# Reloading each part of x one part behind its store: two residual depthwise convolutions on one core

## The chip, the cores and the metric

The kernel runs on 1 core of one Trainium2 chip. The metric is device time in microseconds (us) of one execution, the median of several runs. Profile rows come from one profiled execution.

## The reference

The input x has the shape (32, 384, 56, 56) in float32. Two residual layers are applied one after the other. Each group-normalises x (32 groups of 12 channels, the mean and variance taken over channels, rows and columns of one image), runs a depthwise convolution and adds the result to x.

```python
# layer 0: position term, circular column filter over all 56 rows, bias
x = x + _L0_conv_ref(_gn(x), L0_conv_pe, L0_conv_weight, L0_conv_bias)
# layer 1: 3x3 depthwise filter, padding 1
x = x + _L1_conv_ref(_gn(x), L1_conv_k)
```

## The kernel before

**Units.** The work is cut into 64 units: 32 groups of 12 channels times 2 halves of 16 images. A unit lives in one of six SBUF buffers `X[u % 6]` (rows of the image on partitions, even columns on the lower 64 and odd columns on the upper 64). It is loaded from HBM, normalised into one of three buffers XN, convolved by TensorE (layer 0), added to X in place by VectorE, normalised again, convolved (layer 1), added in place again, and stored from the same buffer.

**Phases.** Every engine runs through phases v, each of 12 steps i, one per channel. In phase v TensorE does the layer 0 matmuls of unit v (L410) and, 30 channels behind (`LAG`), the layer 1 matmuls (L377 centre tap, L385 near neighbours, L393 far neighbours). Small matmuls for the statistics and for the constant rows of the filters stand in the same TensorE queue; `column_sums` (L461, L464) is the first reader of a freshly loaded layer 0 weight tile W0, at step 9 of every second phase. VectorE adds layer 0 (L319) and layer 1 (L328) results and computes a part of the statistics (L275, `bn_stats`). The first `bn_stats` of a unit waits until all six parts of its x have landed; it stands in VectorE's queue among the adds, ahead of those that free the PSUM banks for TensorE. L281 sums the gain row and runs once in each phase.

**SyncE's order.** All x, output and weight transfers are issued by SyncE from one list written out by hand. A unit is moved in six parts of two channels (448 KB each). For each part the loop does:

```python
for u in range(UNITS):
    for p in range(PARTS):
        if p == GAIN_PART and exists(u + 2):
            move_gain(u + 2)
        store(u, p)
        reload(PARTS * u + p - RELOAD_LAG)
        if u % 2 == 1 and p == 3 and (u + 5) // 2 < NGROUP:
            reload_w0((u + 5) // 2)
        if u % 2 == 0 and p == 3 and u // 2 + 2 < NGROUP:
            place_rows(u // 2 + 2)
    # after an odd unit: load_w1 (1008 KB)
```

`store(u, p)` (DMA at L192) waits until layer 1's sum of that part is in X. `reload(part)` waits until the store of `part` has landed and then loads the same part of unit u + 6 into the freed place (DMA at L180). `reload_w0` (L184) loads 354 KB of layer 0 filters and `load_w1` (L187) 1008 KB of layer 1 filters, each once in two units; `move_gain` (L217) moves a row of X into GAIN; `place_rows` is four small DMAs (L210). SyncE works strictly in this order: while it waits for a store to land, nothing behind that wait is issued.

In the texts below, S0 to S5 are the stores of the six parts of a unit, L0 to L5 the reloads of the same parts, and a dash (S0') marks the next unit.

Of the kernel before, what the change touches and what calls it, by code (L numbers as in the profile page):

```python
# [26 lines left out]

LAG = 30
GAIN_PART = 2
RELOAD_LAG = 2  # L30
ACT_STATS = 7
STAT_PARTS = (0, 1, 3, 6, 9)
EARLY_STATS = (4, 4, 4, 2, 4)
# [23 lines left out]
def residual_convs(nc, x_h, w0_h, w1_h, marks_h, out_h):  # L57
    with ExitStack() as ctx:
# [118 lines left out]
        def _(sp):  # L177
# [8 lines left out]
            def load_w1(g):  # L186
                sp.dma_start(W1[g % 2][:], w1_h[g]).then_inc(w1_loaded[g % 2], 16)  # L187

            def store(u, p):
                sp.wait_ge(x2_done, PAIRS * u + (p + 1) * CP // 2)  # L190
                here = slice(p * CP, (p + 1) * CP)
                sp.dma_start(out_h[u, :, p * CP * N:(p + 1) * CP * N],  # L192
                             X[u % NX][:, here].rearrange("p c b v -> p (c b v)")).then_inc(x_stored[u % NX][p], 16)

            def reload(part):
                u, p = part // PARTS, part % PARTS
                if part >= 0 and exists(u + NX):
                    sp.wait_ge(x_stored[u % NX][p], 16 * (u // NX + 1))
                    load_x(u + NX, p)
# [41 lines left out]
# [7 lines that stand above are left out]
# [3 lines left out]
                if u % 2 == 1 and u // 2 + 2 < NGROUP:  # L251
                    for s in range(2):
                        sp.wait_ge(conv1_done[s], CG * (u + 1))
                    load_w1(u // 2 + 2)
            for part in range(PARTS * UNITS - RELOAD_LAG, PARTS * UNITS):
                reload(part)
# [475 lines left out]
```

## Time and profile before

| | us |
|---|---|
| median of 3 runs | 1303.46 |
| lowest and highest run | 1303.13, 1307.39 |
| the profiled execution | 1307.42 |
| its span, first to last instruction | 1305.6 |
| mean granted TensorE clock, share of full speed | 0.995 |

The profiled execution is 3.96 us above the median. Its span leaves out 1.8 us that lie around the first and the last instruction. All sums over the trace belong to this execution.

### The profile page before, as it was taken

Reading aid. Unit: us, or ns where it says so; the run is one execution under the profiler, and the core shown is the slowest. Engines: PE = TensorE matmul, PEld = TensorE weight load, DVE = VectorE, ACT = ScalarE, POOL = GpSimd, SP = SyncE. Lnnn points to the kernel's source line nnn. Section 1 sums busy time; section 2 is a strip of 40 time slices with the busy share of each in tenths; the row PEclk is TensorE's granted clock in tenths of the full one; section 3 lists DMA queues with packets and bytes.
Section 4 is the critical chain, followed back from the end, with each engine's and each line's share of the span. In section 5 each row is a group of like instructions: output and inputs, shape, how many; then the busy total and the mean of one; then the engine's idle time right before and its main releaser. Section 6 shows DMA issues by size and latency. Waiting matters only on the chain.

```text
span 1305.6 us, 42473 instructions
## 1 busy us (share of the span) xinstructions
PE 1261.4 (97%) x15104; PEld 751.3 (58%) x15104; DVE 1146.1 (88%) x1889; ACT 1142.8 (88%) x4676; POOL 1096.1 (84%) x1910
## 2 busy tenths in 40 slices
PE   3699999999999999999999999999999999999998
PEld 1245665655665565665565556556555656656665
DVE  6689998998998998999899999999999999989853
ACT  4589999999999999999999999999999999999740
POOL 1489889888988988988898898898889889889942
PEclk9899999999999999999999999999999999999999
DMA  9369999999999999999999999999999999998533
GB/s 370 143 217 326 322 318 324 335 338 318 327 318 327 334 333 323 329 322 328 324 327 334 328 332 318 333 316 339 337 331 325 317 334 327 329 328 315 190 144 156
DMA packets 123363, 402.74 MB, mean 308 GB/s; under 512 B 14992, under 2 KB 16656, under 8 KB 123152
## 3 DMA queue, kind: packets, MB, share of 16 engines
q1 hardware_dynamic: 123104, 400.02, 87.1%
q8 instruction: 120, 1.97, 0.6%
q14 instruction: 91, 0.75, 0.2%
q10 hardware_dynamic: 48, 0.01, 0.0%
HBM read 220.88 MB, written 176.16 MB: 304 GB/s over the span
## 4 chain that ended last, share of the span: by engine, by line
PE 88%; DMA 5%; DVE 4%; issue 1%; ACT 1%; SPq 1%; POOL 0%; DVEq 0%; POOLq 0%
PE conv L385 24%; PE conv L410 20%; PE conv L393 20%; PE conv L377 20%; DMA X<-x 4%; DVE ST L275 1%; DVE X L328 1%; DVE X L319 1%; PE sums L477 1%; DMA W<-w 1%; ACT SKIP L539 1%; SPq L180 0%; PE sums L427 0%; PE sums L445 0%; PE sums L425 0%
## 5 line engine op out<-in xcount | busy, mean ns | idle before, releaser
L663 POOL TENSOR_SCALAR XN<-X,NEG,SCALE 128x336 f32<-128x336 f32 x1776 | 1074.7, 634 | 69.1 <-PE conv L393 68.7
L385 PE MATMUL conv<-XN,W 64*56 64x448 f32 x3072 | 741.0, 540 | 0.0
L410 PE MATMUL conv<-XN,W 64*57 64x448 f32 x3072 | 727.9, 544 | 11.6 <-POOL XN L663 6.1
L377 PE MATMUL conv<-XN,W 64*56 64x448 f32 x3072 | 724.2, 540 | 2.5 <-DVE X L328 1.9
L393 PE MATMUL conv<-XN,W 64*56 64x432 f32 x3072 | 715.5, 527 | 0.0
L328 DVE TENSOR_TENSOR X<-conv,X 128x896 f32<-128x896 f32 x384 | 418.3, 1089 | 87.5 <-PE conv L393 81.1
L539 ACT ACTIVATE SKIP<-X 128x336 bf16<-128x336 f32 x1024 | 478.1, 470 | 0.0
L319 DVE TENSOR_TENSOR X<-conv,X 128x448 f32<-128x448 f32 (+1 forms) x512 | 429.6, 847 | 28.2 <-PE conv L410 21.1
L385 PEld LDWEIGHTS conv<-XN,W 64*56 64x56 f32 x3072 | 231.8, 127 | 115.2 <-issue 26.9
L393 PEld LDWEIGHTS conv<-XN,W 64*56 64x56 f32 x3072 | 233.1, 126 | 100.3 <-issue 25.3
L275 DVE BATCH_NORM_STATS2 ST<-X 128x6 f32<-128x336 f32 x593 | 265.9, 496 | 20.8 <-DMA X<-x 20.8
L410 PEld LDWEIGHTS conv<-XN,W 64*57 64x57 f32 x3072 | 211.5, 129 | 108.9 <-issue 74.6
L377 PEld LDWEIGHTS conv<-XN,W 64*56 64x56 f32 x3072 | 201.3, 126 | 81.9 <-issue 56.9
L535 ACT ACTIVATE SKIP<-X 128x336 bf16<-128x336 f32 x431 | 201.7, 468 | 4.3 <-DMA X<-x 4.3
L536 ACT ACTIVATE SKIP<-X 128x336 bf16<-128x336 f32 x431 | 201.6, 468 | 0.0
L539 ACT ACTIVATION_READ_ACCUMULATOR SKIP<-X 128x1 f32 x1024 | 194.1, 190 | 0.0
L574 ACT ACTIVATE XN<-X,SHIFT,SCALE 128x336 f32<-128x336 f32 x262 | 159.4, 658 | 9.5 <-POOL SHIFT L659 7.9
L659 POOL TENSOR_TENSOR SHIFT<-NEG,SCALE 128x2 f32<-128x2 f32 (+1 forms) x128 | 26.0, 203 | 115.6 <-DVE SCALE L301 106.1
L536 ACT ACTIVATION_READ_ACCUMULATOR SKIP<-X 128x1 f32 x431 | 80.7, 187 | 0.0
L535 ACT ACTIVATION_READ_ACCUMULATOR SKIP<-X 128x1 f32 x431 | 80.7, 187 | 0.0
L558 ACT ACTIVATE NEG<-sums 128x16 f32<-128x16 f32 x128 | 22.9, 179 | 42.4 <-PE sums L450 27.5
L545 ACT ACTIVATE ST<-ST 128x18 f32<-128x18 f32 (+1 forms) x64 | 15.0, 235 | 38.3 <-DVE ST L275 38.3
(44 smaller groups left out, 579.5 us busy)
## 6 DMA issues: line engine op xcount, KB each, us to landing
X<-x SPq DMA_DIRECT2D x384, 448.0 KB, 5.6
out<-X SPq DMA_DIRECT2D x384, 448.0 KB, 4.4
W<-w SPq DMA_DIRECT2D x32, 1008.0 KB, 8.8
W<-w SPq DMA_DIRECT2D x32, 354.0 KB, 6.7
GAIN<-X SPq DMA_DIRECT2D x64, 42.0 KB
W<-ROWS SPq DMA_DIRECT2D x124, 1.3 KB
MARKS<-marks SPq DMA_DIRECT2D x1, 86.0 KB, 2.0
W<-ROWS ACTq DMA_DIRECT2D x4, 1.3 KB
```

Of the source, the lines that this page charges most:

```text
L275: last = nc.vector.bn_stats(ST0[u % 2][:, b].rearrange("p a s -> p (a s)"), X[u % NX][:, :, b, :])
L319: nc.vector.tensor_tensor(x, conv0[:, n % 3 + 1 - channels:n % 3 + 1, 0:N], x, ALU.add).then_inc(x1_done, 1)
L328: nc.vector.tensor_tensor(x, conv1[pair % 2][:, :, 0:N], x, ALU.add).then_inc(x2_done, 1)
L377: nc.tensor.matmul(conv1[q // 2 % 2][LIVE[s], q % 2, 0:N], W1[u // 2 % 2][PART[s], c, 1, :], normalised(1, u)[PART[s], c].rearrange("p b v ...
L385: nc.tensor.matmul(conv1[q // 2 % 2][LIVE[s], q % 2, 0:N], W1[u // 2 % 2][PART[1 - s], c, 2 - 2 * s, :], normalised(1, u)[PART[1 - s], c]. ...
L393: nc.tensor.matmul(bank[:, :, 1 - s:V - s], W1[u // 2 % 2][PART[1 - s], c, 2 * s, :], normalised(1, u)[PART[1 - s], c, :, s:V - 1 + s], st ...
L410: nc.tensor.matmul(conv0[WIDE[s], n % 3, 0:N], W0[u // 2 % 2][PART[s], c, 1:OUT + 1], normalised(0, u)[PART[s], c].rearrange("p b v -> p ( ...
L535: nc.scalar.activation(skip(), x, ACT.Square, accum_out=st[:, b, 0, 0:1])
L536: nc.scalar.activation(skip(), x, ACT.Copy, scale=1.0 / HALF, accum_out=st[:, b, 0, 1:2]).then_inc(act_images, 1)
L539: nc.scalar.activation(skip(), x, ACT.Square, accum_out=ST1[u % 2][:, b:b + 1]).then_inc(act_images, 1)
L574: last = nc.scalar.activation(normalised(l, u)[:, :, b, :], X[u % NX][:, :, b, :], ACT.Identity, bias=SHIFT[l][u % 2][:, at:at + 1], scale ...
L663: last = nc.gpsimd.tensor_scalar(normalised(l, u)[:, :, b, :], X[u % NX][:, :, b, :], negative_mean(l, u)[:, b:b + 1], SCALE[l][u % 2][:, ...
```

## The change

One constant is changed. The reload that follows the store of part p is now that of the part stored just before it, not of the one before that. The first reload comes one part sooner; the order of everything else in SyncE's list stays.

```diff
-RELOAD_LAG = 2
+RELOAD_LAG = 1
```

The order around an odd unit's end, before: S4 L2 S5 L3 W1 S0' L4 S1' L5 gain S2' L0'. After: S4 L3 S5 L4 W1 S0' L5 S1' L0' gain S2' L1'. Each L still waits for its own S to land.

## Rows read from the trace of the kernel before

**Rows 1.** The page: busy time, share of the span and instructions of each engine.
```profile
PE 1261.4 (97%) x15104; PEld 751.3 (58%) x15104; DVE 1146.1 (88%) x1889; ACT 1142.8 (88%) x4676; POOL 1096.1 (84%) x1910
```

**Rows 2.** Stretches: length, busy us per engine, granted clock, DMA share, GB/s.
```profile
400.00:600.00 200.00, 199.50 (x2460) 118.62 (x2452) 184.13 (x303) 187.53 (x773) 178.18 (x311) 1.00 0.94 327
...
1120.50:1130.00 9.50, 9.50 (x128) 4.59 (x124) 8.02 (x15) 8.86 (x39) 9.28 (x17) 1.00 1.00 383
```

**Rows 3.** Timeline of VectorE: L281, once in each phase; start, duration.
```profile
116.53 0.59 DVE L281 TENSOR_REDUCE NEG<-GAIN 24x16 f32<-24x448 f32 x1
...
923.73 0.59 DVE L281 TENSOR_REDUCE NEG<-GAIN 24x16 f32<-24x448 f32 x1
...
961.86 0.59 DVE L281 TENSOR_REDUCE NEG<-GAIN 24x16 f32<-24x448 f32 x1
...
1153.35 0.59 DVE L281 TENSOR_REDUCE NEG<-GAIN 24x16 f32<-24x448 f32 x1
...
1192.37 0.59 DVE L281 TENSOR_REDUCE NEG<-GAIN 24x16 f32<-24x448 f32 x1
```

**Rows 4.** Waits of VectorE and of TensorE's weight loads, 100 to 1200 us: total, times, longest.
```profile
DVE ST L275 <- DMA X<-x: 12.0, 16, 1.3
...
PEld sums L461 <- DMA W<-w: 0.9, 4, 0.3
```

**Rows 5.** Timeline, VectorE then TensorE: one late x load and what follows.
```profile
1167.73 0.51 DVE L275 BATCH_NORM_STATS2 ST<-X 128x6 f32<-128x336 f32 x1 [1.19 <-DMA X<-x]
...
1169.67 0.59 PE L377 MATMUL conv<-XN,W 64*56 64x448 f32 x2 [0.40 <-DVE X L328]
```

**Rows 6.** Timeline of SyncE's issues, 1142 to 1165 us.
```profile
1145.69 0.34 SPq L192 DMA_DIRECT2D out<-X  x1
...
1146.61 0.55 SPq L184 DMA_DIRECT2D W<-w  x1
...
1152.10 0.34 SPq L192 DMA_DIRECT2D out<-X  x1
...
1153.02 0.78 SPq L187 DMA_DIRECT2D W<-w  x1
1155.06 0.34 SPq L192 DMA_DIRECT2D out<-X  x1
...
1158.89 0.34 SPq L192 DMA_DIRECT2D out<-X  x1
1159.28 0.51 SPq L180 DMA_DIRECT2D X<-x  x1
1160.47 0.56 SPq L217 DMA_DIRECT2D GAIN<-X  x1
1162.08 0.34 SPq L192 DMA_DIRECT2D out<-X  x1
1164.38 0.33 SPq L180 DMA_DIRECT2D X<-x  x1
```

**Rows 7.** Time to landing, 100 to 1200 us: stores L192, then W0 L184.
```profile
DMA to landing us min/median/max: 2.8/4.7/9.3
...
DMA to landing us min/median/max: 5.2/6.7/7.8
```

**Rows 8.** Time to landing of three transfers, issued at 1142.74, 1155.06 and 1159.28 us.
```profile
DMA to landing us min/median/max: 3.8/3.8/3.8
...
DMA to landing us min/median/max: 9.3/9.3/9.3
...
DMA to landing us min/median/max: 8.4/8.4/8.4
```

**Rows 9.** Waits of SyncE, 100 to 1200 us.
```profile
SPq L192 <- DVE X L328: 557.2, 314, 3.0
SPq L180 <- DMA out<-X: 37.3, 41, 1.9
```

**Rows 10.** Timeline of TensorE: the first reader of a reloaded W0.
```profile
1154.55 0.26 PE L461 MATMUL sums<-W,MARKS 64*57 64x12 f32 x4
```

## The prediction

> **What bounds the kernel now.** I read the page first, for busy time by engine [rows 1]: TensorE is busy 97% of the span, the next engine 88%. The stretches say whether that holds throughout [rows 2]: in 400 to 600 us TensorE is busy 199.50 of 200.00 us at the full clock, while the DMA engines are busy 94% at 327 GB/s. So the middle is paced by TensorE, and its idle time is almost nothing. But busy time of pipelined matmuls hides short delays, so the question is how long the same work takes from one pair of units to the next. L281 runs once in each phase on VectorE [rows 3] and serves as a clock. From 923.73 to 961.86 us, two phases, it is 38.13 us; from 1153.35 to 1192.37 us the same work takes 39.02 us. Over all 29 readings of every second L281, from 116.53 to 1192.37 us, 28 pairs take 1075.84 us. The undisturbed pair is 38.12 us, and 28 of those are 1067.36 us. The difference, 8.48 us, is all that the middle can lose.
>
> What makes a long pair long? The waits [rows 4] show VectorE's statistics waiting for x 16 times, 12.0 us in all. Laid beside the pairs, each of the 15 pairs that is over by more than 0.02 us holds one of these waits (the sixteenth, of 0.16 us, costs its pair 0.01), and the nine large excesses (0.60 to 1.01 us) stand with waits of 0.79 to 1.30 us. The timeline [rows 5] shows how it gets to TensorE: the statistics start 1.19 us late at 1167.73, the layer 1 add behind them is late too, and TensorE stands for 0.40 us on it. So late x loads cost this execution up to 8.48 us.
>
> Which load is late? SyncE's issues [rows 6]: the x load that lands last is L5 of an odd unit, issued at 1159.28, 8.4 us to landing [rows 8], that is 1167.68. It stands in the queue behind the 1008 KB of W1 (1153.02), S0' (1155.06) and S1' (1158.89). In the same place one period earlier, 1120.50 to 1130.00 us, the DMA engines move 383 GB/s at a share of 1.00 [rows 2], against 327 on average: a backlog left by W1 is being worked off, and L5 is at its end.
>
> **The change, part by part.** Nothing is added or removed: 384 stores and 384 loads of 448 KB as before. Two things move.
>
> *L5 moves ahead of S1'.* It is issued once S5 has landed. S5 is issued at 1152.10 [rows 6] and takes some 4.3 to 5.7 us, so L5 goes out at 1156.4 to 1157.8 in place of 1159.28, and one store fewer is ahead of it. In a full queue only the bytes ahead count: 448 KB are 459 thousand bytes, at 383 GB/s 1.2 us, at 327 GB/s 1.4 us [rows 2]. If the queue had run dry, the earlier issue would count, 1.5 to 2.9 us. The gain in landing is thus 1.2 to 2.9 us. The longest wait is 1.3 us [rows 4], so all 16 waits go, or all but a tenth of one. That takes off 8.48 us: 1307.42 - 8.48 = 1298.94 us. At the other bound, a saturated queue in which the place of one transfer buys nothing, it takes off 0.
>
> *Each reload now waits for a younger store.* Before, a reload waited for a store two intervals old, and SyncE waited only 41 times, 37.3 us [rows 9]. A store lands after 2.8 to 9.3 us, median 4.7 [rows 7], and the next one follows 3.20 us later on average ((1197.91 - 103.10) / 342). So nearly every reload will now make SyncE wait, by 1.1 to 1.2 us after the next store is out (4.7 - 3.20 - 0.4 for the store's own issue). SyncE can afford it: it idles 557.2 us waiting for VectorE's sums [rows 9], in 314 pieces of 1.8 us. What counts is what is queued behind each wait:
>
> - The next store: not due for 1.8 us, free unless the store lands over some 5.5 us after issue.
> - W1 behind L4: later by about 1.4 us. Its first reader comes more than a phase later; free.
> - The gain move behind L0'. L0' needs S0', which takes 9.3 us here (landed 1164.36) [rows 8]. The gain move goes from 1160.47 to about 1164.8, S2' from 1162.08 to about 1165.4. The next L281, its reader, comes a phase after 1153.35, at about 1172.4, 7.6 us after the new issue; the 42 KB fit in there even behind two stores, so free. If they did not, VectorE would be late as with a late x. The delay of S2' is 3.3 us, and it must be gone before the next W0.
> - W0 behind L2. This one has little cover. W0 is issued at 1146.61, takes 6.7 us at the median and 7.8 at most [rows 7], and is read at 1154.55 [rows 10], 8.86 us after S3 (8.85 in other periods; the weight load comes 0.3 us sooner). This one lands at 1153.71 after 7.1 us. Over the 29 W0 loads of the middle, from the one issued at 109.90 to that at 1185.63, the cover between landing and reading is 0.34 to 3.02 us; the five smallest are 0.34, 0.42, 0.53, 0.56 and 0.84. Four of them already touch the weight loads, 0.9 us in all [rows 4]. A W0 that lands too late stops TensorE directly.
>
> How much later will W0 be? Before, it goes out 0.92 us after S3. After, L2 waits until S2 has landed: in [rows 6, 8] S2, issued at 1142.74, lands after 3.8 us at 1146.54, 0.85 us after S3; L2 and W0 follow within 0.5 us, so W0 goes out at 1147.04, +0.43. I did the same for all 29. S2 lands 0.44 to 2.17 us after S3, and the delay of W0 is that plus 0.5 minus 0.92. Setting each delay against its own cover (less 0.3), eight periods exceed it: 0.38, 0.20, 1.04, 0.70, 0.74, 0.73, 0.76 and 0.01 us, 4.56 us in all. That is the dear end: the issue delay comes through in full. The cheap end is 0: W0 stands behind S3 and L2 as it stood behind S3 and L1, and where the queue is full, its landing is set by the bytes ahead, which are the same. The share of 94% says mostly full, the launch of a burst every 3.2 us says not always. I take the middle, 2.3 us.
>
> Does the 3.3 us delay of S2' reach the next W0? SyncE late issues store, wait, load, store at once. With a store landing in 4.7 us and 0.45 us for an issue, a part then takes about (4.7 + 0.45) / 2 = 2.6 us instead of 3.2, so 0.6 us is won back per part. Walking it from S2' of [rows 6]: S3' 0.7 late, S4' 2.6 late by the four row DMAs (before it was 1.8), S0'' 1.2 late, S1'' on time. I take 0 for the carry. If the stores land 1 us slower than I assume, some of it survives.
>
> *Sum:* 1307.42 - 8.48 + 2.3 = 1301.2 us, in terms of the profiled execution. This lies 3.96 us above the median run. If its surplus is a fixed cost of being profiled, the median would go to 1297.3; if it is more of the same late loads, the floor of 1298.94 stays and the median has less to win. One of the three plain runs took 1307.39, so the surplus occurs without a profile too, which speaks for the second; I weigh it 3 to 1 and get 1300.2 us, 3.3 under the median. A measurement of this kernel can tell about 0.3%, 3.9 us, from no change; 1300.2 is just inside.
>
> **The rivals.**
>
> *A. Nothing to win.* The backlog behind W1 is worked off at the same time whatever the order, L5 lands within 0.3 us of where it did, or the W0 stalls take all that the x waits give. For it: the share of 1.00 at 383 GB/s in that stretch [rows 2]. Against: one store less is ahead of L5. 1303.5 us.
>
> *B. SyncE's wait becomes the new stall (slower).* The lateness of S2' behind the wait for S0', or stores that take longer because a load now stands nearer to them, reaches W0. With all 29 W0 loads 0.5 us later still than the dear end, the same sum over the covers is 9.86 us, with 1 us more 18.97: 1298.94 + 9.86 = 1308.8 us and 1298.94 + 18.97 = 1317.9 us. It decides from about 0.4 us of carried delay, where the sum passes 8.4 (4.5 to make up what is won against the median, and 3.9 more). For it: stores of up to 9.3 us [rows 7] and a cover as small as 0.34. Against: 557.2 us of idle time on SyncE [rows 9]. The same direction is what the Trainium skill's rule asks one to expect (DMA: Bandwidth & Descriptors, Rules for kernel authors): issue a transfer early and wait on its semaphore late, so that its fixed cost is overlapped. By that rule moving the wait up to one store interval is a loss, at least the dear end, 1303.5 us or more; the trace supports it so far as stores outlast the interval of 3.20 us.
>
> *C. The wins come whole.* The surplus of the profiled execution is fixed and W0 is covered: 1303.46 - 8.48 = 1295.0 us. For it: 0.92 us between S3 and W0 leaves a queue of 0.9 MB ahead of W0. Against: the run of 1307.39.
>
> **How the numbers follow.** Forecast (waits gone, W0 costs 0 to 4.6, so 1297 to 1303.5): 0.47, of which 0.21 is faster by over 0.3%. A: 0.17. B: 0.26, nearly all slower. C: 0.10, faster. Faster 0.31, same 0.44, slower 0.25. The range reaches from C's 1295.0 to a little beyond B's first price, 1310; beyond lie the dear part of B and a tail below.
>
> **What would show it.** After the change the waits of SyncE on landing stores should rise from 41 to some 300, near 400 us (329 of 342 stores in the middle outlast the next interval). VectorE's 16 waits for x should be 0 to 2, and L281's pairs should stay near 38.12 us; L5 of [rows 6] should be issued 1.5 to 2.9 us after S0' and not 4.2. The W0 issue should be 1.0 to 2.7 us after S3, and the wait of L461 on W should be 1 to 5 us. I am wrong if x is still waited for, if W0 goes out more than 3 us after S3, or if S2' stays over 3 us late through S3''. A rise in the landing times of stores by 1 us or more at the same 327 GB/s would be the first sign of B.

## The result: 8% slower

| | median us | runs | ratio to before, 95% interval |
|---|---|---|---|
| before | 1304.39 | 1303.13 to 1307.39 (4) | |
| the change | 1412.51 | 1408.21 to 1417.67 (4) | 1.0827 [1.0793, 1.0861] |

The forecast was 1300.2 us in a range of 1295.0 to 1310.0. The time went the other way, and far outside the range.

The first part of the page after, then the stretch of 400 to 600 us; the rows of before are [rows 1] and [rows 2].

```profile
PE 1291.9 (92%) x15104; PEld 756.7 (54%) x15104; DVE 1151.6 (82%) x1889; ACT 1145.9 (81%) x4676; POOL 1101.7 (78%) x1910
```

```profile
400.00:600.00 200.00, 188.78 (x2276) 110.09 (x2273) 169.60 (x278) 172.83 (x713) 165.21 (x287) 0.97 0.92 304
```

TensorE, which idled 0.50 us in this stretch, now idles 11.22, and the DMA engines move 304 GB/s instead of 327. No engine is busy throughout, so none of them sets the pace by its own work. L281 again serves as a clock. Its first and last reading of the 28 pairs of units that [rows 3] measured:

```profile
116.26 0.59 DVE L281 TENSOR_REDUCE NEG<-GAIN 24x16 f32<-24x448 f32 x1
...
1286.63 0.59 DVE L281 TENSOR_REDUCE NEG<-GAIN 24x16 f32<-24x448 f32 x1
```

They take 1170.37 us, 41.80 per pair. Against the undisturbed 38.12 the middle loses 103.0 us, where it lost 8.5 before. So 94.5 of the 100.8 us between the two profiled executions (1408.21 - 1307.42) are lost in the middle. The waits from 100 to 1200 us, SyncE's first (of before: [rows 9]), then those of TensorE's weight loads and of VectorE ([rows 4]):

```profile
SPq L180 <- DMA out<-X: 611.7, 287, 6.4
SPq L192 <- DVE X L328: 64.1, 67, 3.1
...
PEld sums L461 <- DMA W<-w: 79.9, 25, 5.2
...
DVE ST L275 <- DMA X<-x: 5.1, 6, 1.6
```

SyncE has changed from an engine that waits for VectorE's sums (557.2 us) into one that waits for stores to land (611.7 us). TensorE's weight loads wait for W0 25 times, in nearly every second phase. This is SyncE's list on a stretch with one W0 load:

```profile
1108.89 0.33 SPq L180 DMA_DIRECT2D X<-x  x1
1109.27 0.43 SPq L192 DMA_DIRECT2D out<-X  x1
1111.04 0.33 SPq L180 DMA_DIRECT2D X<-x  x1
1111.47 0.59 SPq L217 DMA_DIRECT2D GAIN<-X  x1
1112.11 0.41 SPq L192 DMA_DIRECT2D out<-X  x1
1113.99 0.33 SPq L180 DMA_DIRECT2D X<-x  x1
1114.37 0.81 SPq L192 DMA_DIRECT2D out<-X  x1
1117.95 0.33 SPq L180 DMA_DIRECT2D X<-x  x1
1118.38 0.38 SPq L184 DMA_DIRECT2D W<-w  x1
```

L180 is a reload, L192 a store, L217 the gain move and L184 the W0 load. Nearly every store here goes out some 0.4 us behind a reload, as soon as SyncE is let go, so it was due before. From 200 to 1200 us, 222 of 286 stores go out within 0.75 us of the issue before them (the row DMAs aside); before it was 1 of 312. SyncE seldom catches up. The stores themselves take longer. Their time to landing from 100 to 1200 us ([rows 7] for before, median 4.7):

```profile
DMA to landing us min/median/max: 2.9/6.0/9.6
```

The means are 5.9 us here and 5.0 before.

W0 goes out at 1118.38, 4.01 us after S3 (1114.37). Over all 27 W0 loads of the middle it is 2.3 to 4.7 us, median 3.1; in before it was 0.92. S3 itself is late as well. What this does on TensorE:

```profile
1123.85 0.28 PE L461 MATMUL sums<-W,MARKS 64*57 64x12 f32 x4 [1.72 <-DMA W<-w]
```

### The profile page after: what moved, and what is told of

Read it like the earlier page. It is cut to its first block, busy times and chain, and to the rows that moved or that the text cites. A ratio compares the mean times of both kernels' runs of the same rounds, so it can differ in the third digit from the quotient of the medians.

```text
span 1406.4 us, 42473 instructions
## 1 busy us (share of the span) xinstructions
PE 1291.9 (92%) x15104; PEld 756.7 (54%) x15104; DVE 1151.6 (82%) x1889; ACT 1145.9 (81%) x4676; POOL 1101.7 (78%) x1910
## 4 chain that ended last, share of the span: by engine, by line
PE 58%; DMA 32%; SPq 4%; DVE 2%; issue 2%; POOL 2%; ACT 0%; DVEq 0%; POOLq 0%
DMA out<-X 19%; PE conv L385 16%; PE conv L393 14%; PE conv L410 13%; PE conv L377 11%; DMA W<-w 11%; SPq L210 2%; DMA X<-x 2%; SPq L180 2%; POOL XN L663 2%; PE sums L477 1%; DVE ST L275 1%; DVE X L328 1%; DVE X L319 1%; SPq L217 1%
## 5 line engine op out<-in xcount | busy, mean ns | idle before, releaser
L410 PE MATMUL conv<-XN,W 64*57 64x448 f32 x3072 | 742.1, 553 | 12.4 <-DVE X L319 6.2
L385 PE MATMUL conv<-XN,W 64*56 64x448 f32 x3072 | 750.9, 549 | 0.0
L377 PE MATMUL conv<-XN,W 64*56 64x448 f32 x3072 | 736.2, 548 | 2.2 <-DVE X L328 1.1
L393 PE MATMUL conv<-XN,W 64*56 64x432 f32 x3072 | 727.0, 536 | 0.0
L393 PEld LDWEIGHTS conv<-XN,W 64*56 64x56 f32 x3072 | 231.5, 129 | 108.1 <-issue 29.9
L410 PEld LDWEIGHTS conv<-XN,W 64*57 64x57 f32 x3072 | 214.7, 131 | 113.2 <-issue 75.7
L584 ACT ACTIVATE W<-sums 128x12 f32<-128x12 f32 x32 | 6.1, 192 | 109.9 <-PE sums L453 103.3
L461 PE MATMUL sums<-W,MARKS 64*57 64x12 f32 x128 | 9.6, 219 | 75.2 <-DMA W<-w 75.0
```

The lines of the kernel that those rows point to most:

```text
L377: nc.tensor.matmul(conv1[q // 2 % 2][LIVE[s], q % 2, 0:N], W1[u // 2 % 2][PART[s], c, 1, :], normalised(1, u)[PART[s], c].rearrange("p b v ...
L385: nc.tensor.matmul(conv1[q // 2 % 2][LIVE[s], q % 2, 0:N], W1[u // 2 % 2][PART[1 - s], c, 2 - 2 * s, :], normalised(1, u)[PART[1 - s], c]. ...
L393: nc.tensor.matmul(bank[:, :, 1 - s:V - s], W1[u // 2 % 2][PART[1 - s], c, 2 * s, :], normalised(1, u)[PART[1 - s], c, :, s:V - 1 + s], st ...
L410: nc.tensor.matmul(conv0[WIDE[s], n % 3, 0:N], W0[u // 2 % 2][PART[s], c, 1:OUT + 1], normalised(0, u)[PART[s], c].rearrange("p b v -> p ( ...
```

## The experiments

Each was timed beside the kernel before on the same chip, whose median was 1303.2 to 1304.6 us.

**Place of W0, under the change.**

```diff
+                    if u % 2 == 1 and p == 2 and (u + 5) // 2 < NGROUP:
+                        reload_w0((u + 5) // 2)
                     store(u, p)
...
-                    if u % 2 == 1 and p == 3 and (u + 5) // 2 < NGROUP:
-                        reload_w0((u + 5) // 2)
```

> The change, with the W0 load issued ahead of S2 (right behind the gain move) and not behind S3 and L2. In the changed kernel TensorE's matmuls and weight loads wait for W0 in every second phase, up to 5.2 us at a time. Theory 'place of W0': the young waits cost only because W0 is queued behind them; with W0 issued two list places sooner the 16 late x loads and the W0 stall both go, and the time is 1299 to 1315 us. Rival 'closed loop': with one store in flight at a wait, SyncE, the store's landing (median 6.0 us after the change) and the reload form a loop that takes about 3.5 us per part (41.8 us per 12 parts) against the 3.18 us that TensorE needs; moving one transfer only hands the stall to the next one (x loads, gain or stores), and the time stays at 1370 to 1415 us.

Measured: 1417.62 us, ratio 1.0872 [1.0851, 1.0894]. The largest waits of this kernel on VectorE and on TensorE, 100 to 1200 us:

```profile
DVE ST L275 <- DMA X<-x: 99.2, 42, 4.2
...
PE conv L377 <- DVE X L328: 64.6, 34, 3.7
```

The W0 stall is gone and the time is not. The late x loads have taken its place. Stores go out every 3.54 us, in the change every 3.49. W0 was a victim, not the cause. What stands is the closed loop: a store must land before SyncE issues the reload and the next store, and that next store's landing is waited for in turn.

**The wait without the order.**

```diff
+                    young, q = (part + 1) // PARTS, (part + 1) % PARTS
                     sp.wait_ge(x_stored[u % NX][p], 16 * (u // NX + 1))
+                    sp.wait_ge(x_stored[young % NX][q], 16 * (young // NX + 1))
```

> The kernel before with its order of transfers kept (each reload two parts behind), but each reload also waits for the younger store to land, as in the change. Theory 'the wait': it is waiting for the young store on SyncE that costs, whatever is loaded behind it; then the time is that of the changed kernel or above, 1400 to 1430 us, with W0 late by the same few us. Rival 'the order': it is the new order of transfers in the DMA queue (a load right behind the store that frees its place) that makes them slow; then the time stays near 1304 us, at most 1315.

Measured: 1419.20 us, 1.0885 [1.0835, 1.0936]. The order of the transfers in the queue is that of the kernel before, and the whole loss is there. So it is the wait on SyncE, not the order. Its waits, 100 to 1200 us:

```profile
SPq L200 <- DMA out<-X: 592.5, 275, 8.5
SPq L192 <- DVE X L330: 58.3, 69, 3.0
```

This kernel also issues its x loads later than before. That alone does not explain it: with all reloads three parts behind (below) the loads are later too, and there SyncE waits 603.9 us for VectorE, none for stores, and the kernel loses 67 us.

**Only the last part of a unit early.**

```diff
-                    reload(PARTS * u + p - RELOAD_LAG)
+                    if p != 1:
+                        reload(PARTS * u + p - RELOAD_LAG)
+                    if p == 0:
+                        reload(PARTS * u - 1)
```

> Two parts behind as before, but the reload of part 5 of each unit is issued right behind that of part 4, after S0' and ahead of S1'. One young wait in six parts, at the longest interval between two stores (3.83 us). If the gain that the prediction saw is real (late x loads cost up to 8.5 us in the trace of before) and a single young wait is repaid before W0's turn, L5 lands 1.2 to 2.9 us sooner, VectorE's 16 waits for x go and the time is 1295 to 1301 us. If the late x loads cost nothing that another wait doesn't take over, 1303 to 1306 us. If even one young wait starts the closed loop, W0 becomes late and the time is over 1315 us.

Measured: 1299.12 us (1297.62 to 1300.66), 0.9962 [0.9949, 0.9976]: 0.4% under before, small but clear of the noise. Its waits on SyncE and on VectorE, 100 to 1200 us:

```profile
SPq L192 <- DVE X L331: 459.9, 300, 2.6
SPq L180 <- DMA out<-X: 86.9, 87, 2.7
...
DVE ST L278 <- DMA X<-x: 0.9, 3, 0.5
```

The statistics' waits for x fall from 12.0 to 0.9 us, and the 28 pairs of the middle are 38.0 to 38.5 us. In the odd units L5 is issued 1.6 us after S0' in place of 4.2, and lands 10.2 us after S0' in place of 11.6 (medians). The gain that the prediction read from the trace is real, and it needs one young wait in six.

**W0 early in the kernel before.** The edit of the first experiment with the two-part distance kept.

> The kernel before with only the W0 load moved ahead of S2. Control for the place of W0. In before TensorE's weight loads waited for W0 0.9 us in all, so at most 1 us is to be won there; W0's 354 KB now stand ahead of S2, L0, S3 and L1, so L5 of the unit, two units' backlog later, is hardly touched. Theory: 1302 to 1306 us. If the earlier W0 spreads the weights' bytes better ahead of W1 and so relieves L5, 1297 to 1301 us.

Measured: 1302.11 us, 0.9987 [0.9976, 0.9998]. That is inside the expected 1302 to 1306 us. From 100 to 1200 us seven waits for x are left, 4.5 us in all.

**How many young waits.** Parts 3, 4 and 5 early:

```diff
-                    reload(PARTS * u + p - RELOAD_LAG)
+                    now = PARTS * u + p
+                    if (now - 2) % PARTS not in (3, 4, 5):
+                        reload(now - 2)
+                    if (now - 1) % PARTS in (3, 4, 5):
+                        reload(now - 1)
```

> Reloads of parts 3, 4 and 5 one part behind their store, those of parts 0, 1 and 2 two parts behind: three young waits in a row and then three old ones. One young wait per unit gave 1299 us and six gave 1412. If the loop forms only when no old wait lets SyncE catch up, 1297 to 1310 us. If the cost is in proportion to the number of young waits, (3 - 1) of (6 - 1) of 113 us over 1299: about 1344 us.

Measured: 1300.42 us, 0.9978 [0.9966, 0.9991]. Then parts 1 to 5 early (the same edit, with part 0 alone two behind):

> Reloads of parts 1 to 5 one part behind their store, that of part 0 two parts behind: five young waits and one old one in six. Three young waits gave 1300 us, six 1412. If one old wait per unit is enough for SyncE to catch up, under 1315 us. If the loop needs several old waits to be opened again, 1360 to 1412 us.

Measured: 1353.48 us, 1.0386 [1.0346, 1.0425]. That lies between the two expectations. With all parts three behind (`RELOAD_LAG = 3`):

> All reloads three parts behind their store. SyncE's waits for landing stores go (37 us in before). Each x load is issued one store interval (3.2 us) later than in before and has one more store ahead of it, 1.2 to 1.4 us of transfer. VectorE's waits for x, which were 16 with 12.0 us in all, grow: in the odd units by 1.2 to 3.2 us each, and the even units, which had none, may wait too. 28 pairs x 1.2 to 3.2 us: 1338 to 1394 us. If late loads were only a symptom and cost nothing further, 1303 to 1310 us.

Measured: 1370.10 us, 1.0491 [1.0450, 1.0533]. The waits for x, 100 to 1200 us:

```profile
DVE ST L275 <- DMA X<-x: 69.0, 51, 3.3
```

| young waits in six | 0 | 1 | 3 | 5 | 6 |
|---|---|---|---|---|---|
| us | 1303.4 | 1299.1 | 1300.4 | 1353.5 | 1412.5 |
| us between stores, 200 to 1200 us | 3.20 | 3.18 | 3.19 | 3.33 | 3.49 |

The price is not the same for each wait: three cost nothing, the step from three to five costs 53 us, that from five to six 59. Three young waits make SyncE wait 345.7 us for stores (207 times), and none of it reaches the end: between them SyncE still waits 236.7 us for VectorE, so it catches up. But these kernels differ in the place of the young waits too. With parts 3 to 5 early, no young wait stands right ahead of S3 or W0; with parts 1 to 5 early L1 and L2 do, and TensorE's weight loads wait for W0 in that kernel:

```profile
PEld sums L465 <- DMA W<-w: 57.2, 25, 4.1
```

W0 goes out only 1.3 us after S3 there (median), so most of this lateness is that of S3 itself, carried along the list. No run separates number from place. On the other side the distance of three costs 67 us, with 69.0 us of waits for late loads.

**SyncE's own issue time as a term of the loop.** The four row DMAs to ScalarE, under the change and in the kernel before:

```diff
                     copy_rows(rows_group(v - 1))
+                    if rows_group(v - 1) >= 2:
+                        place_rows(rows_group(v - 1))
...
-                    if u % 2 == 0 and p == 3 and u // 2 + 2 < NGROUP:
-                        place_rows(u // 2 + 2)
```

> The change, with the four row DMAs of each second unit issued by ScalarE instead of SyncE (same transfers). They hold SyncE for 2.88 us in every 12 parts. Theory 'SyncE is in the closed loop': SyncE never waits for TensorE any more (222 of 286 stores go out right behind a load), so its own issue time adds in full to the 41.8 us that 12 parts take; without it they take about 38.9 us, and the 1412 us become 1412 - 29 x 2.9 = 1328 us, 1315 to 1345. Rival 'bandwidth': the DMA engines need 3.49 us per part whatever SyncE does; then the pause of SyncE was filled with transfer time and the time stays at 1400 to 1420 us.

> The same move of the row DMAs to ScalarE in the kernel before, as control. SyncE idles there, so both theories expect no loss on SyncE; ScalarE takes up to 2.9 us of issue per two units of the 38.1 us, of which it idles 12%. 1298 to 1310 us.

Measured: 1406.41 us (1.0794 [1.0772, 1.0816]) under the change, 1381.08 us (1.0598 [1.0582, 1.0614]) in the kernel before. The forecast for the control missed, and so the pair tells nothing of the loop: ScalarE, idle 12% of the span before, now holds up TensorE. TensorE's largest wait in the control, ScalarE's own largest idle time (a DMA issue does not count as busy, so its time shows as idle), and the issue of the row DMAs on ScalarE's queue:

```profile
PE sums L423 <- ACT ST L543: 59.3, 27, 2.8
...
ACT SKIP L537 <- issue: 85.0, 27, 3.7
```

```profile
L596 ACTq DMA_DIRECT2D W<-ROWS x124: 668/672/1347, 8.2 to 1272.2; - x124
```

Four issues of 0.67 us in two units stand ahead of the squares of a unit (L537), and the statistics come late. 29 times 4 x 0.67 us is 78 us, as much as the control lost (77.5). Merging the four DMAs into two, left on SyncE, avoids that:

```diff
-                for t in range(2):
-                    for row in (ONE, SIDE + ONE):
-                        sp.dma_start(W0[g % 2][row:row + 1, t * PAIRS:(t + 1) * PAIRS, 1:OUT + 1],
-                                     ROWS[t * SIDE + OUT:t * SIDE + OUT + 1]).then_inc(rows_placed[g % 2], 16)
+                for row in (ONE, SIDE + ONE):
+                    sp.dma_start(W0[g % 2][row:row + 1, :, 1:OUT + 1].rearrange("p (t c) i -> p t c i", t=2),
+                                 ROWS[OUT:SIDE + OUT + 1:SIDE]).then_inc(rows_placed[g % 2], 16)
```

> The change, with the constant rows of W0 placed by two DMAs in place of four (the same bytes, all still issued by SyncE where they were). SyncE loses 2.88 us in 12 parts to the four, about 1.44 to the two. Theory 'SyncE's own issue time is a term of the closed loop': 12 parts take 41.8 - 1.4 = 40.4 us and the time is 1412 - 29 x 1.4 = 1371 us, 1355 to 1390. Rival 'the loop is the landing alone': row DMAs are issued while a landing would be waited for anyway, and the time stays at 1405 to 1417 us.

> The same merging of the row DMAs in the kernel before, as control. SyncE idles there; both theories: 1300 to 1307 us, with perhaps one or two us won because S4' is no longer late.

Measured: 1396.76 us (1389.85 to 1405.51; 1.0706 [1.0644, 1.0768]) under the change, 1304.94 us (1.0005 [0.9990, 1.0021]) in the kernel before. The four DMAs held SyncE for 2.88 us and the two hold it for 1.09, so it has 1.79 us less to issue in each pair; the expectation had taken 1.44. Under the change this takes off 15.8 us, in the kernel before nothing, so SyncE's issue time is a term of the loop. (The merging also leaves two DMAs fewer in the queue, which no run separates.) By the medians the gain is 0.55 us per pair (15.8 / 29), by L281 in the two traces 0.40 (41.80 - 41.39): some two to three tenths of the issue time saved, and no better known than that, as the slowest run here (1405.51) lies 3 us under the fastest of the change (1408.21). That the rest passes while a store is in flight anyway is a reading, not shown.

**What sets the landing.** Both kernels are the change. The first leaves out half of each store, the second half of each reload (their results are incomplete by that):

```diff
-                here = slice(p * CP, (p + 1) * CP)
-                sp.dma_start(out_h[u, :, p * CP * N:(p + 1) * CP * N],
+                here = slice(p * CP, p * CP + CP // 2)
+                sp.dma_start(out_h[u, :, p * CP * N:(p * CP + CP // 2) * N],
```

```diff
-                    load_x(u + NX, p)
+                    sp.dma_start(X[u % NX][:, p * CP:p * CP + CP // 2].rearrange("p c b v -> p (c b v)"),
+                                 x_h[u + NX, :, p * CP * N:(p * CP + CP // 2) * N]).then_inc(x_loaded[u % NX], 16)
```

> The change, but each store writes only the first of its two channels (224 KB in place of 448; half of the output is left out). All waits and their places stay. Theory 'landing is bytes in flight': between two reloads there are 672 KB in place of 896, stores land after about 6.0 x 0.75 = 4.5 us, under twice TensorE's interval of 3.18 less SyncE's own 0.45, the loop opens, SyncE again waits for VectorE, and the time is 1298 to 1310 us. Rival 'landing is a fixed delay per wait': stores still land after 5.5 to 6 us and the time stays over 1380 us.

> The change, but each reload reads only the first of its two channels (the other keeps old data; x loads of units 6 and above are half left out). The stores are whole. If a store's landing is set by its own bytes, it is unchanged at 5.5 to 6 us and the time stays over 1380 us. If it is set by all that is in flight beside it, the loads that stand ahead of it among this, it falls to about 4.5 us and the time is 1298 to 1310 us.

Measured: 1298.37 us (0.9959 [0.9946, 0.9971]) and 1299.08 us (0.9969 [0.9959, 0.9979]). Time to landing of the stores from 100 to 1200 us, with half stores and then with half reloads:

```profile
DMA to landing us min/median/max: 1.9/3.0/8.1
```

```profile
DMA to landing us min/median/max: 2.5/3.6/8.3
```

The second is the telling one. Its stores are whole and every young wait is in place, and yet they land after 3.6 us instead of 6.0. So the landing is not a fixed delay, and not the store's own bytes alone; the reloads in flight beside it are in it. It is also below the 4.7 us of the kernel before, whose stores go out at the same pace beside whole reloads. It fell further than the 4.5 us expected. What goes with that: the loop is open, and only 59 of 314 stores still go out within 0.75 us of the issue before them (13 of 314 with half stores), against 222 of 286. With 25% less to move, the change runs at the floor.

**The best of both.** Part 5 early and W0 early.

> The kernel before with the reload of part 5 one part sooner (1299.1 us alone) and the W0 load ahead of S2 (1302.1 us alone). Both take away the same late x loads, so they don't add: 1297 to 1300 us. If W0 still touches TensorE in the first of them, up to 1 us less than that one.

Measured: 1299.03 us (1297.83 to 1299.88), 0.9968 [0.9956, 0.9981]. It equals the last part early alone: the two gains do not add.

## Why the prediction was wrong, point by point

*What bounds the kernel, and what is to be won: right.* The floor of 1298.94 us was worked out from L281's pairs; five kernels with full or cut transfers reach 1298.4 to 1300.4 us. The 8.48 us belong to the profiled execution; against the median the floor promised 4.5 us (1303.46 - 1298.94), and the last part early wins 5.5 (1304.63 - 1299.12). The runs of before spread from 1300.46 to 1308.70, which goes with the reading weighed 3 to 1, that the surplus of the profiled execution was more of the same late loads; no trace shows it.

*L5 lands sooner: right where it was tried alone.* One young wait per unit takes the waits for x from 12.0 to 0.9 us, and L5 lands 1.4 us sooner against S0', inside the 1.2 to 2.9 us. (The 1.5 to 2.9 us after S0' at which L5 was to be issued should read 1.3 to 2.7, by the prediction's own times; it was 1.0 to 2.1.) In the change itself the waits for x fell to 5.1 us (6 waits), and this gain is buried.

*SyncE can afford the waits: wrong.* Some 300 waits and 400 us were expected; it was 287 and 611.7 us. 557.2 us of idle time is an average, and it was used as if each wait could draw on it. The prediction had cited a rule of the Trainium skill beside rival B (DMA: Bandwidth & Descriptors, Rules for kernel authors: issue early, wait late). With all six waits moved its direction held, by far more than the 1303.5 us put beside it; with one or three moved the time did not rise (1299.1 and 1300.4 us).

*The carry to the next W0: this step failed.* It read "With a store landing in 4.7 us and 0.45 us for an issue, a part then takes about (4.7 + 0.45) / 2 = 2.6 us instead of 3.2, so 0.6 us is won back per part." (The division by two: the next store is out while one is waited for, so two parts share a landing.) The main term was taken from the wrong state. 4.7 us is the landing of stores that TensorE's pace spaces out. When SyncE is late, it issues load and store 0.4 us apart, and the landing is 6.0 us. Then (6.0 + 0.45) / 2 = 3.2 us: nothing is won back per part. The sum also leaves out what the row DMAs, the gain move and the weights cost SyncE, of which its walk counts the row DMAs alone; 3.49 us per part were measured. So the carry, put at 0, never ended. The prediction named the weak place itself: "If the stores land 1 us slower than I assume, some of it survives." They landed 1.3 us slower at the median and 0.9 in the mean, and a rise of 1 us or more was also its first sign of B. Late SyncE keeps stores slow, and slow stores keep SyncE late. The half reloads show the other state of the same list, 3.6 us and no loss.

*W0's thin cover: right, and misleading.* W0 became the stall, with 79.9 us of waits. But the price of rival B was built on a carried delay of 0.5 to 1 us and on W0 alone, 1308.8 to 1317.9 us; W0 went out 3.1 us after S3 at the median, where 1.0 to 2.7 was expected, S3 itself was late, and with W0 moved away the time was no less. When a loop sets the pace, the sum over the cover of one victim is no bound of the loss. B named the right cause, SyncE's wait and stores that take longer, with a chance of 0.26, but its dearer price was 14.4 us over the median (1317.9 - 1303.5) where 108.1 came, less than a seventh.

What stays open: why merging the row DMAs gives back only two to three tenths of the issue time saved; whether the number of young waits or their place ahead of W0 makes 5 cost 50 us where 3 cost nothing; and the split of the 6.0 us of landing into bytes ahead and spacing.

## What to carry to other kernels

Before a wait for a landing is moved nearer to its issue, ask whether the issuing engine can still catch up once it is late. Take the landing time with the transfers back to back, not spaced by compute, add all that the engine issues in a step, and set this against the pace of the bound engine. If the two are near each other, a delay is not won back, and then the cover of any single transfer is no bound of the loss. Move the one wait that matters (here that of the last part of a unit) and leave the others old, so that the issuing engine can catch up.

## What the runs showed of the hardware

TensorE's granted clock fell behind a stall. Four neighbouring stretches of the change:

```profile
908.00:912.00 4.00, 2.40 (x26) 1.26 (x18) 4.00 (x7) 3.37 (x16) 4.00 (x7) 1.00 0.93 305
912.00:916.00 4.00, 2.30 (x36) 1.60 (x40) 1.16 (x5) 0.64 (x4) 3.21 (x6) 0.87 0.77 269
916.00:920.00 4.00, 4.00 (x44) 2.55 (x40) 1.72 (x3) 3.12 (x12) 0.20 (x1) 0.71 0.99 308
920.00:924.00 4.00, 4.00 (x58) 1.93 (x54) 3.24 (x5) 3.43 (x11) 3.68 (x7) 1.00 0.95 366
```

TensorE is busy 2.40 and 2.30 of the first two stretches of 4.00 us. The granted clock is 0.87 of full speed in the second and 0.71 in the third, that is partly the lower of its two levels (1.2 in place of 2.4 GHz), though TensorE is busy throughout the third; at 920 to 924 us it is back at 1.00. Over the execution the clock is 0.975 against 0.995, and TensorE's busy time grew by 30.5 us (1291.9 - 1261.4) for the same instructions. Whether that lengthened the run is not shown, as SyncE's loop set the pace.

In these traces the DMA engines' busy share says little of how much they move: 0.92 at 304 GB/s after, 0.94 at 327 before, 1.00 at 383 in the backlog of [rows 2].

The landing of a 448 KB store depends on what is in flight beside it: at the median 6.0 us with reload and store issued back to back, 4.7 us with whole reloads and stores spaced by compute, 3.6 us with reloads of half the size.
